# Attention with selected blocks and a routed expert layer: tile 0 of the experts moved ahead of the last output chunk, routing steps moved by one tile, two projection rows moved ahead of the last scores

## Chip, cores and metric

One core of one Trainium2 chip runs the whole kernel. The metric is the device time of one execution in microseconds (us); the time before is the median of three runs.

## The reference, cut to what matters

```python
x = x + attn(layernorm(x), Wq, Wk, Wv, Wg, Wo)      # 8 sequences of 512 rows, width 512, 16 heads of 128
x = x + ffn(layernorm(x), W_r, b_r, W1, b1, W2, b2)

# attn, per head: q, k (rotated) and v; three softmaxes over the same scores:
#   block means (blocks of 64), the causal rows of the selected blocks (8 of 8), a window of 64
o = o_cmp * g_cmp + o_slc * g_slc + o_swa * g_swa;   return o @ Wo
# ffn, per sequence: the 128 rows with the largest weight = x @ W_r + b_r (K = 0.125 * 1024)
h = gelu(x[top] @ W1 + b1);   blk = h @ W2 + b2      # hidden width 2048
out[top] = blk * weight[top] (0 for the row at the threshold);   other rows: x itself
```

Every matrix product is done in three passes of 32-bit matmuls: each operand is split into a high part (written in the reduced fp32r form) and a low part (what is left), and hi*hi, hi*lo and lo*hi are added up in PSUM.

## The kernel before, in words

Each engine has a program of its own, and semaphores tie them together. The order in which an engine does things is written out by hand; nothing is scheduled by a planner. PE is TensorE, ACT ScalarE, DVE VectorE, POOL GpSimd; SP only issues DMAs.

**Attention** (`attend`). A unit `u` is one head of one sequence; there are U = 128, counted from 0. In the body of unit `u`, PE projects its q and k (L650), computes the scores of unit u-1 (L693), transposes the probabilities of unit u-2 (L707), projects values (L663) and multiplies the transposed probabilities with values (L728). ACT copies PSUM to SBUF and takes high parts and exponentials; DVE masks, sums and mixes, and takes low parts (`values_low`, L932; `pt_low`, L902); POOL rotates q and k and takes their low parts (L608). After the last unit two short bodies follow: `body(PAIRS, 0, 0)` with the last scores, and `body(PAIRS, 0, 1)` with the last transposes. The transposed probabilities go to three PSUM banks in three groups (`pt_bank`).

**Output projection** (`Chunks`). Heads are taken in four chunks of four for each sequence b: `chunks.product(pe, b, k, rows)` multiplies chunk k with Wo (L1132); a row is one block of 128 sequence rows, and has 12 matmuls of 128x512. ACT makes a chunk's high part `o_hi`, POOL its low part `o_lo` in one instruction of 128x2048 (`low`, L1113). At the end of attention, the rows of chunks (0, 0) and (0, 1) are interleaved by hand with the two short bodies, and row 3 of chunk (0, 0) needs the bank that ACT frees with `output_out` (L795). ACT also takes the high parts of Wo (`high_wo`, L1088).

**Routing** (`project_and_route`, `batches`). While PE runs the chunks of sequence b+1, DVE and ACT do the second layernorm of sequence b and find its 128 rows: x1 = x + product (L1420), mean and variance (L1423 to L1429), the root on ACT (L1300), z2 (L1446), the router weight (L1453, L1456), a diagonal `diag` (L1464) that PE turns into a row (L1370), counts and the selection (L1472 to L1484), slots (PE L1379, L1380), a one-hot matrix (L1497) and the list `info` of chosen rows (PE L1387, copied by ACT in L1317). POOL then fetches the chosen rows of z2 by an indirect DMA (`fetch_z`, L1220), and PE transposes them (`turn_rows`, L1228). SP stores the rest x1 in four pieces (L1272) after DVE's `base` step (L1503).

**Experts** (`experts`). The hidden width is cut into 16 tiles f, and the sequences into two groups of four, so there are tiles n = 0 to 31. For a tile, SP loads two weight blocks (`load`, L1567 and L1568), ACT takes their high parts (`high`, L1637), POOL their low parts (`low`, L1592), PE computes the hidden tile (`hidden`, L1674, 12 matmuls), ACT applies gelu (L1642) and takes its high part (L1644), DVE its low part `hid_lo` (L1717), and PE multiplies it with W2 (L1693, 12 matmuls; `product` below). Weights have three buffers, the hidden tile two. In `step(n)` PE runs hidden(n+1) and then the product of tile n. Tiles 0 to 5 (`EARLY` = 6) are put between the routing steps of the last sequence, which has no chunks to run beside it, by the calls `first(n)` in each engine's `body(b, more)`. In the tiles 8 to 11 POOL also fetches four sequences' output rows (`fetch`), and `rows` is cleared by one memset of DVE (L1739).

Of the kernel before, what the change touches and what calls it, by code (L numbers as in the profile page):

```python
# [16 lines left out]
P = 128  # L17
# [14 lines left out]
PTOFF = [0, 512, 896, 1152]  # L32
# [364 lines left out]
def attend(nc, phase, banks, m, gates, gates_full, xt_hi, xt_lo, weights, rope_d, misc_d, o_dram, gates_dram, chunks):  # L397
# [60 lines left out]
    def pt_bank(u, g):  # L458

        if isinstance(u, int) and u >= U:  # L460
            return banks[((6, 5, 7), (0, 1, 2))[u - U][g]]
        return banks[(6, 5, 4)[g]]

# [181 lines left out]
    def tensor(pe):  # L645
# [22 lines left out]
        def body(p, k, j, project=True, score=True, end=True):  # L668
# [27 lines left out]
            if end:  # L696
# [4 lines left out]
                for g, js in enumerate(((0,), (1,), (2, 3))):  # L701
# [9 lines left out]
            if project:  # L711
                pe.wait_ge(weights.v_split, p * 2 + 2)
                if not begun:
                    pe.wait_ge(v_lo_done, u)
                project_values(b, s)
            if end:

                if not project:
                    pe.wait_ge(v_lo_done, min(u, U))
                n = 0  # L720
                for i in range(T):
# [5 lines left out]
                    for v, x in ((v_hi, pt_hi), (v_hi, pt_lo), (v_lo, pt_hi)):  # L727
                        last = nc.tensor.matmul(out_bank(u)[:, PTQ0[i]:N], v[:, slot, i % 2, :], x[:, PTOFF[i]:PTOFF[i] + w],  # L728
# [29 lines left out]
    def scalar(act):  # L758
# [14 lines left out]
        def pt_high(u, g):  # L773
            w = (512, 384, 384)[g]
            act.wait_ge(pt_ready, (u - 2) * 3 + g + 1)
            nc.scalar.activation(pt_hi[:, PTOFF[g]:PTOFF[g] + w], pt_bank(u, g)[:, 0:w], ACT.Copy).then_inc(pt_hi_done, 1)  # L776
# [35 lines left out]
        def body(p, k, j, project=True, score=True, end=True, values=True, output=True, split=False, first=False):  # L812
# [10 lines left out]
            if project:  # L823
                evacuate(u, 1)
            if first is not False:
# [50 lines left out]
        for n in range(10, H):  # L876
            chunks.high_wo(act, n)
# [4 lines left out]
    def vector(dve):  # L882
# [16 lines left out]
        def pt_low(u, g):  # L899
            w = (512, 384, 384)[g]  # L900
            dve.wait_ge(pt_hi_done, (u - 2) * 3 + g + 1)
            nc.vector.tensor_tensor(pt_lo[:, PTOFF[g]:PTOFF[g] + w], pt_bank(u, g)[:, 0:w],  # L902
                                    f32(pt_hi[:, PTOFF[g]:PTOFF[g] + w]), ALU.subtract).then_inc(pt_lo_done, 1)

# [128 lines left out]
class Chunks:  # L1033
# [107 lines left out]
def project_and_route(nc, at, chunks, attention, banks, m, late_d, x, wr, br, w1, b1, w2, b2, out):  # L1141
# [104 lines left out]
    with nc.Block() as block:  # L1246
# [41 lines left out]
        def _(act):  # L1288
# [5 lines left out]
            def body(b, more):  # L1294
                if more:
                    high(b + 1, 1)
                else:
                    first(0)
                act.wait_ge(step, b * NS + 9)
                nc.scalar.activation(sd[:], ve[:], ACT.Sqrt).then_inc(sd_ready, 1)  # L1300
                if not begun(b):
                    z_high(act, b - 1)
                    act.wait_ge(z_rows_loaded, b * 16)
# [9 lines left out]
                else:  # L1313
                    for f in range(1, EARLY):
# [7 lines left out]
            first, rest = ex_scalar(act)  # L1322
# [29 lines left out]
        def _(pe):  # L1352
# [3 lines left out]
            def body(b, more):  # L1356
# [5 lines left out]
                else:  # L1362
                    pe.wait_ge(x1_ready, B * T + 1)
                    first(0)
                    turn_rows(pe, b - 1)
                    first(1)
                    first(2)
# [6 lines left out]
                else:  # L1374
                    first(3)
                    first(4)
# [6 lines left out]
                else:  # L1383
                    first(5)
# [8 lines left out]
            first, rest = ex_tensor(pe)  # L1393
# [4 lines left out]
        def _(dve):  # L1398
            v = nc.vector

            def body(b, more):
# [9 lines left out]

                dve.wait_ge(x_loaded, b * 16 + 16)
# [17 lines left out]
                if not more:  # L1430
                    first(0)
# [15 lines left out]
                if not more:  # L1447
                    first(1)
                dve.wait_ge(small_loaded, 64)
                for t in range(T):  # L1450
                    dve.wait_ge(z2_ready, b * T + t + 1)
# [15 lines left out]
                if not more:  # L1467
                    first(2)
# [306 lines left out]
```

## Time and profile before

| what | value |
|---|---|
| time of the kernel, median of three runs | 2373.87 us (2372.65 to 2376.27) |
| the profiled execution: its own time, and its span | 2379.06 us, span 2377.1 us |
| TensorE, matmuls busy | 2309.4 us, 97% of the span |
| DVE, POOL, ACT busy | 1844.1, 1633.4, 1489.1 us |
| mean granted clock of TensorE | 0.994 of full speed |

The profiled execution took 1.96 us more than its span, and 5.19 us more than the median. A busy share is a mean over stages; where TensorE waits is read stage by stage. The stages in the span: the first layernorm to 59, attention to about 1821, chunks and routing to about 2173, and the experts to the end.

### The profile page before, as it was taken

To read this page: it belongs to the slowest core of one execution; us is meant where nothing else is said; L and a number is where in the kernel's file an instruction comes from. 1 tells how busy PE (TensorE), PEld (TensorE's weight loads), DVE (VectorE), ACT (ScalarE), POOL (GpSimd) and SP (SyncE) were. 2 spreads that over 40 slices of the span, in tenths; PEclk is the share of its full clock that TensorE was granted. 3 is DMA by queue.
4 is the path that set the end of the run, shared out by engine and by line. 5 is a ranking of instruction groups with operands and counts; after the bars stand their busy time and mean duration, and the time that the engine had idled before them with its cause. 6 is when DMAs were issued, how large, how long until landed. Compare 5 with 4: busy or idle time off the path is not lost.

```text
span 2377.1 us, 42098 instructions
## 1 busy us (share of the span) xinstructions
PE 2309.4 (97%) x13200; PEld 2031.2 (85%) x13200; DVE 1844.1 (78%) x6091; ACT 1489.1 (63%) x4174; POOL 1633.4 (69%) x1273
## 2 busy tenths in 40 slices
PE   6899999999999999999999999999998999998998
PEld 5799899988988998999899898888887788886787
DVE  8589898988988898898989898888884665566511
ACT  6577777777777777777777777777773111113343
POOL 2677877787777778777877877787883444444554
PEclk9999999999999999999999999999999999999999
DMA  5222222222222222222222222223333444453332
GB/s 173 74 58 64 73 76 54 72 78 63 59 72 78 54 67 82 64 58 76 74 63 59 73 76 54 71 83 93 85 89 123 167 170 153 152 196 105 110 117 80
DMA packets 143601, 213.34 MB, mean 90 GB/s; under 512 B 15008, under 2 KB 53280, under 8 KB 143392
## 3 DMA queue, kind: packets, MB, share of 16 engines
q1 hardware_dynamic: 137248, 196.17, 28.1%
q10 hardware_dynamic: 4224, 8.39, 0.9%
q0 software_dynamic: 1920, 6.24, 0.8%
q8 instruction: 101, 1.65, 0.3%
q14 instruction: 108, 0.88, 0.1%
HBM read 90.47 MB, written 53.22 MB: 60 GB/s over the span
## 4 chain that ended last, share of the span: by engine, by line
PE 66%; DVE 11%; POOL 9%; ACT 5%; DMA 3%; issue 2%; SPq 0%; POOLq 0%; ACTq 0%; DVEq 0%
PE bank L650 19%; PE bank L1132 13%; PE bank L663 10%; PE bank L693 7%; PE bank L728 7%; PE bank L707 4%; DMA s_swap<-s_full 3%; PE bank L1693 3%; PE bank L1674 3%; POOL s_full L600 3%; POOL s_swap L601 3%; POOL s_full L604 3%; DVE bank L892 1%; DVE pt_lo L902 1%; DVE shift L888 1%
## 5 line engine op out<-in xcount | busy, mean ns | idle before, releaser
L600 POOL TENSOR_TENSOR s_full<-s_full,rope 128x512 f32<-128x512 f32 x256 | 334.2, 1305 | 328.6 <-DMA s_swap<-s_full 328.3
L604 POOL TENSOR_TENSOR s_full<-s_full,s_swap 128x512 f32<-128x512 f32 x256 | 330.9, 1292 | 37.6 <-POOL s_swap L601 0.9
L601 POOL TENSOR_TENSOR s_swap<-s_swap,rope 128x512 f32<-128x512 f32 x256 | 330.9, 1293 | 0.0
L608 POOL TENSOR_TENSOR qk_lo<-s_full,qk_hi 128x512 fp32r<-128x512 f32 x256 | 326.3, 1294 | 0.0
L776 ACT ACTIVATE pt_hi<-bank 128x384 fp32r<-128x384 f32 (+1 forms) x384 | 174.4, 528 | 226.1 <-PE bank L707 226.1
L663 PE MATMUL bank<-wv_hi,xt_hi 128*128 128x256 f32 x1024 | 300.3, 293 | 0.0
L782 ACT ACTIVATE bank<-bank,shift 128x512 f32<-128x512 f32 (+3 forms) x512 | 257.1, 502 | 57.7 <-DVE bank L892 57.4
L663 PE MATMUL bank<-wv_hi,xt_lo 128*128 128x256 f32 x1024 | 290.0, 283 | 0.0
L663 PE MATMUL bank<-wv_lo,xt_hi 128*128 128x256 f32 x1024 | 289.9, 283 | 0.0
L1113 POOL TENSOR_TENSOR o_lo<-o_raw,o_hi 128x2048 fp32r<-128x2048 f32 x31 | 144.3, 4654 | 212.0 <-ACT o_hi L1292 185.5
L892 DVE TENSOR_REDUCE bank<-bank 128x8 f32<-128x512 f32 (+3 forms) x512 | 253.1, 494 | 0.0
L888 DVE TENSOR_REDUCE shift<-bank 128x1 f32<-128x512 f32 (+3 forms) x512 | 246.2, 481 | 0.0
L910 DVE SCALAR_TENSOR_TENSOR bank<-bank,coef,cb 128x192 f32<-128x192 f32 (+1 forms) x512 | 195.4, 405 | 55.0 <-ACT probs L801 55.0
L788 ACT ACTIVATE win<-win,shift 128x192 f32<-128x192 f32 (+1 forms) x512 | 225.6, 441 | 0.0
L771 ACT ACTIVATE qk_hi<-s_full 128x512 fp32r<-128x512 f32 x256 | 161.4, 630 | 91.1 <-POOL s_full L604 86.9
L902 DVE TENSOR_TENSOR pt_lo<-bank,pt_hi 128x384 fp32r<-128x384 f32 (+1 forms) x384 | 206.9, 594 | 8.4 <-ACT pt_hi L776 8.4
L650 PE MATMUL bank<-xt_hi,wq_hi 128*128 128x512 f32 x512 | 207.9, 406 | 0.8 <-PEq L201 0.8
L1132 PE MATMUL bank<-wo_hi,o_hi 128*128 128x512 f32 x512 | 205.2, 401 | 1.7 <-ACT s_swap L795 1.6
L650 PE MATMUL bank<-xt_hi,wq_lo 128*128 128x512 f32 x512 | 200.4, 391 | 0.0
L1132 PE MATMUL bank<-wo_hi,o_lo 128*128 128x512 f32 x512 | 200.4, 391 | 0.0
L1132 PE MATMUL bank<-wo_lo,o_hi 128*128 128x512 f32 x512 | 200.0, 391 | 0.0
L650 PE MATMUL bank<-xt_hi,wk_hi 128*128 128x512 f32 x512 | 199.2, 389 | 0.0
(190 smaller groups left out, 6899.1 us busy)
## 6 DMA issues: line engine op xcount, KB each, us to landing
s_swap<-s_full SPq DMA_DIRECT2D x512, 128.0 KB, 2.3
o_scratch<-s_swap SPq DMA_DIRECT2D x128, 256.0 KB, 2.0
o_raw<-o_scratch SPq DMA_DIRECT2D x32, 1024.0 KB, 5.4
w_raw<-in_L_ffn_W SPq DMA_DIRECT2D x64, 256.0 KB, 2.9
xin<-in_L_attn_x SPq DMA_DIRECT2D x14, 1024.0 KB, 5.5
z_scratch<-z ACTq DMA_DIRECT2D x8, 1024.0 KB, 4.3
out<-x SPq DMA_DIRECT2D x32, 256.0 KB, 2.1
wq_raw<-in_L_attn_Wq SPq DMA_DIRECT2D x16, 256.0 KB, 3.0
```

The lines of the kernel that those rows point to most:

```text
L600: nc.gpsimd.tensor_tensor(s_full[k][:], s_full[k][:], rope[:, 0, :], ALU.mult).then_inc(cos_done[k], 1)
L601: nc.gpsimd.tensor_tensor(s_swap[k][:], s_swap[k][:], rope[:, 1, :], ALU.mult).then_inc(sin_done[k], 1)
L604: nc.gpsimd.tensor_tensor(s_full[k][:], s_full[k][:], s_swap[k][:], ALU.add).then_inc(roped[k], 1)
L608: nc.gpsimd.tensor_tensor(qk_lo[k][:], s_full[k][:], f32(qk_hi[k][:]), ALU.subtract).then_inc(lo_done[k], 1)
L650: last = nc.tensor.matmul(banks[QK_BANK[k]][:, :], w[k][s][:, c, :], v[:, b, c, :], start=(n == 0), stop=(n == 3 * C - 1))
L663: last = nc.tensor.matmul(out, x[:, b, c, at:at + P], w[:, c, :], start=(n == 0), stop=(n == 3 * C - 1), skip_group_check=True)
L782: nc.scalar.activation(n, n, ACT.Exp, bias=shift1[:, t:t + 1], scale=-1.0, accum_out=sums[:, 1, t:t + 1]).then_inc(exp_row, 1)
L788: nc.scalar.activation(win[:, t, lo:], win[:, t, lo:], ACT.Exp, bias=shift2[:, t:t + 1], scale=-1.0, accum_out=sums[:, 2, t:t + 1]).then_i ...
L888: nc.vector.tensor_reduce(shift1[:, t:t + 1], n[:, 0:(t + 1) * P], AX.X, ALU.min)
L892: nc.vector.reduce_sum(sc[:, t, 0:nb], n[:, 0:nb * BS].rearrange("p (n s) -> p n s", s=BS), AX.X).then_inc(row_read, 1)
L902: nc.vector.tensor_tensor(pt_lo[:, PTOFF[g]:PTOFF[g] + w], pt_bank(u, g)[:, 0:w], f32(pt_hi[:, PTOFF[g]:PTOFF[g] + w]), ALU.subtract).then ...
L1132: last = self.nc.tensor.matmul(self.bank(b, t)[:, :], o[k % 2][:, g, t * P:(t + 1) * P], w[:, k * self.G + g, :], start=(k == 0 and n == 0 ...
```

## The change

It has four parts. At the end of attention, row 1 of chunk (0, 0) comes before the last scores, the transposes of unit U use the banks 6, 7 and the free half of bank 1, and row 3 of chunk (0, 1) comes between the last transposes and the last output product; on ACT, the six `high_wo` come after the copy `output_out`. In `Chunks.low`, POOL's instruction of 128x2048 becomes four of 128x512, for every chunk. In the last sequence, hidden tile 0 comes before the last chunk, DVE's memset comes at the start, and each tile's work on DVE and ACT stands at another place between the routing steps, with PE's hidden tile now a call of its own. `fetch` moves from the tiles 8 to 11 to the tiles 9 to 12. Cut to its core:

```diff
     def pt_bank(u, g):
         if isinstance(u, int) and u >= U:
-            return banks[((6, 5, 7), (0, 1, 2))[u - U][g]]
+            return (banks[6], banks[7], banks[1][:, 2 * P:])[g] if u == U else banks[g]
...
+                    if not project and g == 1:
+                        pe.wait_ge(v_lo_done, min(u, U))
...
         pe.wait_ge(evacuated[0], U)
         chunks.product(pe, 0, 0, rows=(0,))
-        pe.wait_ge(v_lo_done, U)
+        pe.wait_ge(evacuated[1], U)
+        chunks.product(pe, 0, 0, rows=(1,))
         body(PAIRS, 0, 0, project=False)
-        chunks.product(pe, 0, 0, rows=(1, 2))
+        chunks.product(pe, 0, 0, rows=(2,))
         pe.wait_ge(out_evacuated, U)
         chunks.product(pe, 0, 0, rows=(3,))
-        chunks.product(pe, 0, 1)
-        body(PAIRS, 0, 1, project=False, score=False)
+        chunks.product(pe, 0, 1, rows=(0, 1, 2))
+        body(PAIRS, 0, 1, project=False, score=False, between=lambda: chunks.product(pe, 0, 1, rows=(3,)))
...
     def low(self, pool, b, k):
-        self.nc.gpsimd.tensor_tensor(self.o_lo[k % 2][:], self.o_raw[k % 2][:], f32(self.o_hi[k % 2][:]),
-                                     ALU.subtract).then_inc(self.lo_split, 1)
+        for g in range(self.G):
+            last = self.nc.gpsimd.tensor_tensor(self.o_lo[k % 2][:, g], self.o_raw[k % 2][:, g], f32(self.o_hi[k % 2][:, g]), ALU.subtract)
+        last.then_inc(self.lo_split, 1)
...
                 else:
                     first(0)
+                    first(1)
                 act.wait_ge(step, b * NS + 9)
                 nc.scalar.activation(sd[:], ve[:], ACT.Sqrt).then_inc(sd_ready, 1)
+                if not more:
+                    weights_high(3)
...
+                if not more:
+                    first(2)
...
                 else:
-                    for f in range(1, EARLY):
+                    weights_high(4)
+                    for f in range(3, EARLY + 1):
                         first(f)
                 act.wait_ge(info_ready, b + 1)
...
                 else:
+                    hidden(1)
                     pe.wait_ge(x1_ready, B * T + 1)
-                    first(0)
+                    product(0)
                     turn_rows(pe, b - 1)
-                    first(1)
-                    first(2)
+                    hidden(2)
+                    product(1)
+                    hidden(3)
+                    product(2)
+                    hidden(4)
...
+                if more == "next":
+                    pe.wait_ge(zsel_lo_done, B // 2)
+                    hidden(0)
                 if more:
                     chunk(b + 1, 3)
+                else:
+                    product(5)
...
+                if not more:
+                    clear()
+                    dve.wait_ge(lo_split, B * K)
+                    first(0)
                 dve.wait_ge(x_loaded, b * 16 + 16)
...
                 if not more:
                     first(5)
+                    keep()
+                    first(6)
...
-            if 8 <= f < 8 + GB:
-                fetch(g * GB + f - 8)
+            if 9 <= f < 9 + GB:
+                fetch(g * GB + f - 9)
...
-        def body(n):
+        def body(n, ahead=True):
...
-            if n + 2 < NT:
+            if ahead and n + 2 < NT:
                 high(n + 2)
```

The first place is TensorE at the end of attention. L1132 and L1151 are rows of a chunk (12 matmuls, of which the first stands here), L693 and L708 the last scores, L707 and L724 transposes, L728 and L745 the output product. Before:

```order
L1132 MATMUL bank<-wo_hi,o_hi_953 128x512 [waits wo_lo_split,lo_split,q_evacuated]
...
L693 MATMUL bank<-qk_hi_965,qk_hi_964 128x128 [waits k_lo_done,probs_ready,q_lo_done,v_lo_done]
...
L707 MATMUL bank<-misc,probs 128x128 [waits far_mixed,probs_ready,out_evacuated]
...
L728 MATMUL bank<-pt_hi,v_hi 128x512 [waits pt_lo_done,pt_hi_done,v_lo_done]
...
L1132 MATMUL bank<-wo_hi,o_hi_953 128x512 [waits out_evacuated]
...
L1132 MATMUL bank<-wo_hi,o_hi_955 128x512 [waits wo_lo_split,lo_split]
```

And in the changed kernel:

```order
L1151 MATMUL bank<-wo_hi,o_hi_953 128x512 [waits wo_lo_split,lo_split,q_evacuated]
...
L1151 MATMUL bank<-wo_hi,o_hi_953 128x512 [waits k_evacuated]
...
L708 MATMUL bank<-qk_hi_965,qk_hi_964 128x128 [waits probs_ready,k_lo_done,q_lo_done]
...
L724 MATMUL bank<-misc,probs 128x128 [waits v_lo_done]
...
L1151 MATMUL bank<-wo_hi,o_hi_953 128x512 [waits out_evacuated]
...
L1151 MATMUL bank<-wo_hi,o_hi_955 128x512 [waits wo_lo_split,lo_split]
```

A second chunk row stands before the scores, and the wait for DVE's low values (`v_lo_done`) has moved from the scores to the second group of transposes.

The second place is ACT in the last sequence, at its copy of `info`. `w_hi_1017` and `w_hi_1020` belong to weight tile 7, `w_hi_1018` and `w_hi_1021` to tile 8; `w12_loaded2` is the landing of tile 8's load. Before:

```order
L1637 ACTIVATE w_hi_1017<-w_raw_1011 128x512 [waits hid_ready,w12_loaded1]
L1637 ACTIVATE w_hi_1020<-w_raw_1014 128x512 [waits step_done]
L1317 ACTIVATE info<-bank 128x2 [waits info_ready]
L1642 ACTIVATE hid_1029<-bank,b_sb 128x512 [waits hid_ready]
L1644 ACTIVATE hid_hi_1031<-hid_1029 128x512 [waits gelu_done]
L1637 ACTIVATE w_hi_1018<-w_raw_1012 128x512 [waits hid_ready,w12_loaded2]
L1637 ACTIVATE w_hi_1021<-w_raw_1015 128x512 [waits step_done]
```

And in the changed kernel:

```order
L1681 ACTIVATE w_hi_1017<-w_raw_1011 128x512 [waits hid_ready,w12_loaded1]
L1681 ACTIVATE w_hi_1020<-w_raw_1014 128x512 [waits step_done]
L1686 ACTIVATE hid_1029<-bank,b_sb 128x512 [waits hid_ready]
L1688 ACTIVATE hid_hi_1031<-hid_1029 128x512 [waits gelu_done]
L1681 ACTIVATE w_hi_1018<-w_raw_1012 128x512 [waits hid_ready,w12_loaded2]
L1681 ACTIVATE w_hi_1021<-w_raw_1015 128x512 [waits step_done]
L1343 ACTIVATE info<-bank 128x2 [waits info_ready]
```

The copy of `info` now stands behind the high parts of tile 8. On SP the load of tile 8 stands behind the four stores of the last x1 in both kernels, and on POOL `fetch_z` stands ahead of the low parts of tile 8 in both.

## Rows read from the trace of the kernel before

**Rows 1.** The page's first line.

```profile
span 2377.1 us, 42098 instructions
```

**Rows 2.** Waits of TensorE from 1781 us to the end: us, times, longest.

```profile
PE bank L1693 <- DVE hid_lo L1717: 9.9, 6, 4.0
PE bank L1370 <- DVE diag L1464: 4.3, 2, 2.3
PE bank L693 <- DVE v_lo L932: 3.8, 1, 3.8
PE bank L1132 <- ACT s_swap L795: 1.6, 1, 1.6
```

**Rows 3.** Three stretches: length, busy us by engine, granted clock, DMA share, GB/s.

```profile
1784.30:1820.70 36.40, 29.28 (x141) 24.59 (x141) 21.45 (x64) 17.74 (x43) 12.61 (x4) 0.95 0.22 73
1904.20:1950.50 46.30, 46.30 (x212) 38.12 (x211) 26.61 (x66) 8.54 (x7) 19.89 (x7) 1.00 0.48 164
2174.20:2233.50 59.30, 49.78 (x198) 38.68 (x199) 35.89 (x70) 22.24 (x36) 22.58 (x17) 0.91 0.28 93
```

**Rows 4.** Timeline of TensorE, end of attention: start, length, instruction, idle before.

```profile
1781.31 0.44 PE L1132 MATMUL bank<-wo_hi,o_hi 128*128 128x512 f32 x1
1788.09 0.47 PE L693 MATMUL bank<-qk_hi,qk_hi 128*128 128x128 f32 x1 [3.81 <-DVE v_lo L932]
1802.91 0.50 PE L1132 MATMUL bank<-wo_hi,o_hi 128*128 128x512 f32 x1 [1.63 <-ACT s_swap L795]
1816.64 1.25 PE L707 MATMUL bank<-misc,probs 128*128 128x128 f32 x10
1818.75 0.47 PE L728 MATMUL bank<-pt_hi,v_hi 128*128 128x512 f32 x1 [0.85 <-ACT pt_hi L776]
```

**Rows 5.** Timelines of POOL, DVE and ACT at the end of attention.

```profile
1783.40 2.52 POOL L608 TENSOR_TENSOR qk_lo<-s_full,qk_hi 128x512 fp32r<-128x512 f32 x2
1786.70 0.73 DVE L926 SCALAR_TENSOR_TENSOR probs<-win,coef,bank 128x192 f32<-128x192 f32 x2
1799.15 3.22 ACT L1088 ACTIVATE wo_hi<-wo_raw 128x512 fp32r<-128x512 f32 x6
1802.27 0.59 ACT L795 ACTIVATE s_swap<-bank 128x512 f32<-128x512 f32 x1
```

**Rows 6.** Timeline of TensorE in the last sequence's routing.

```profile
2174.20 0.50 PE L1674 MATMUL bank<-zsel_hi,w_hi 128*128 128x512 f32 x1 [0.85 <-DVE x L1420]
2198.16 0.77 PE L1693 MATMUL bank<-w_hi,hid_hi 128*128 128x512 f32 x1 [4.01 <-DVE hid_lo L1717]
2203.42 1.03 PE L1370 MATMUL bank<-diag,late 128*128 128x512 f32 x1
2233.55 0.40 PE L1674 MATMUL bank<-zsel_hi,w_hi 128*128 128x512 f32 x1
```

**Rows 7.** Timelines of DVE, SP, ACT and POOL around the load of tile 8.

```profile
2222.98 2.73 DVE L1503 SCALAR_TENSOR_TENSOR x<-b_all,wsel,x 128x512 f32<-128x512 f32 x4
2226.18 0.39 SPq L1567 DMA_DIRECT2D w_raw<-in_L_ffn_W  x1
2229.93 1.15 ACT L1637 ACTIVATE w_hi<-w_raw 128x512 fp32r<-128x512 f32 x2 [1.51 <-DMA w_raw<-in_L_ffn_W]
2163.96 1.11 POOL L1220 DMA_INDIRECT z_rows<-z_scratch,z_at  x1 [0.77 <-POOL z_at L1215]
```

**Rows 8.** Timelines of POOL and DVE where their instructions overlap.

```profile
1856.04 4.56 POOL L1113 TENSOR_TENSOR o_lo<-o_raw,o_hi 128x2048 fp32r<-128x2048 f32 x1 [6.66 <-ACT o_hi L1292]
1856.14 4.50 DVE L1456 TENSOR_SCALAR wcol<-wraw,br_all 128x4 f32<-128x4 f32 x1
2156.89 1.33 DVE L1497 TENSOR_SCALAR onehot<-late,slot_sb,sel 128x128 f32<-128x128 f32 x1
2253.08 5.04 POOL L1592 TENSOR_TENSOR w_lo<-w_raw,w_hi 128x512 fp32r<-128x512 f32 x4
2254.37 4.30 DVE L1717 TENSOR_TENSOR hid_lo<-hid,hid_hi 128x512 fp32r<-128x512 f32 x1 [3.56 <-ACT hid_hi L1644]
```

More of the change, by code:

```diff
@@ L31 @@
 E1W = 1280
-PTOFF = [0, 512, 896, 1152]
 PTQ0 = [0, 128, 256, 384]
@@ L666, in project_values, with body @@
             last.then_inc(projected[2], 1)
-        def body(p, k, j, project=True, score=True, end=True):
+        def body(p, k, j, project=True, score=True, end=True, between=None):
             u = unit(p, k, j)
@@ L824, in body @@
                 evacuate(u, 1)
+            if first == 2:
+                for n in range(10, H):
+                    chunks.high_wo(act, n)
             if first is not False:
@@ L1321, in _ @@
             attend_scalar(act)
-            first, rest = ex_scalar(act)
+            first, weights_high, rest = ex_scalar(act)
             high(1, 0)
@@ L1374, in body @@
                 else:
-                    first(3)
-                    first(4)
+                    product(3)
+                    hidden(5)
                 pe.wait_ge(sel_ready, b + 1)
@@ L1383, in body @@
                 else:
-                    first(5)
+                    product(4)
+                    hidden(6)
                 pe.wait_ge(onehot_ready, b * T + T)
@@ L1446, in body @@
                     v.tensor_scalar(z2[:, t], x1[:, t], mv[:, t, 0:1], y[:, t:t + 1], ALU.subtract, ALU.mult).then_inc(z2_ready, 1)
-                if not more:
-                    first(1)
                 dve.wait_ge(small_loaded, 64)
                 for t in range(T):
+                    if not more and t == 2:
+                        first(2)
                     dve.wait_ge(z2_ready, b * T + t + 1)
@@ L1467, in body @@
                 if not more:
-                    first(2)
+                    first(3)
                 dve.wait_ge(row_ready, b + 1)
                 for t in range(T):
+                    if not more and t == 2:
+                        first(4)
                     after()
@@ L1484, in body, with keep @@
                 v.tensor_tensor(selcum[:, 3:4], selcum[:, 2:3], sel[:, 2:3], ALU.add).then_inc(sel_ready, 1)
[L1485 to L1492 removed]
+                def keep():
+                    for t in range(T):
+                        v.scalar_tensor_tensor(out=x1[:, t], in0=z2[:, t], scalar=unsel[:, t:t + 1], in1=x1[:, t],
+                                               op0=ALU.mult, op1=ALU.add).then_inc(x1_kept, 1)
+                if more:
+                    keep()
                 dve.wait_ge(slot_ready, b + 1)
@@ L1657, in first @@
             else:
-                body(n)
+                body(n, ahead=n not in (1, 2))
         def rest():
             for g in range(NG):
-                tiles(g, body)
-        return first, rest
+                tiles(g, body, begun=EARLY + 1)
+        return first, high, rest
     def tensor(pe):
@@ L1699, in step @@
                 turn_rows(pe, B - 1)
-        def first(n):
-            if n == 0:
-                pe.wait_ge(zsel_lo_done, GB)
-                hidden(0)
-            step(n)
         def rest():
@@ L1709, in rest @@
                 tiles(g, step)
-        return first, rest
+        return hidden, product, rest
     def vector(dve):
```

60 lines of the change are left out of this document (32 added, 28 removed).

## The prediction

> **What bounds the kernel now.** I read the windows first, then TensorE's waits, then its timeline where the waits lie, and last the engines it waits for. In a looped sequence TensorE is busy for all of 46.30 us at a granted clock of 1.00 [rows 3]: there nothing but less TensorE work could help, and the change takes none away. Its pace follows from 60 matmuls of 128x512 between 1802.91 and 1816.64 [rows 4]: 13.73/60 = 0.229 us, so 2.75 for twelve (a chunk row, a hidden tile or a tile's product) and 11.0 for a chunk. Two stretches lie lower: the end of attention (29.28 busy of 36.40, clock 0.95) and the last sequence's routing (49.78 of 59.30, clock 0.91) [rows 3]. All the waits that matter are there, but for two of 4.3 together for `diag` [rows 2]. So the change can win only by these waits and by the low clock behind them.
>
> **End of attention.** Row 0 of chunk (0, 0) starts at 1781.31 and is done 2.75 later, at 1784.1; then TensorE idles 3.81 for DVE's low values, and the scores start at 1788.09 [rows 4]. With row 1 put in between it is busy until 1786.8. What the scores still need is there by then: POOL's low parts end at 1783.40+2.52 = 1785.92, and the last probabilities at 1786.70+0.73 = 1787.43 [rows 5], which only the last of the four score blocks needs. I take 1787.0, 1.1 earlier. The scores also ran slow: a mean clock of 0.95 over 36.4 us is 0.05x36.4/0.5 = 3.6 us at the lower level (1.2 GHz), which costs 1.8; I put 1.2 of it to the scores, which follow the long wait.
>
> Next late is ACT. Row 3 starts at 1802.91 behind ACT's copy, which stands behind six `high_wo`: 1799.15+3.22, then 0.59 [rows 4, 5]. In the change the copy comes first, where `high_wo` began, and that point moves with the scores by 1.1+1.2: 1796.85, copy done at 1797.45, row 3 at 1797.5. Gain 5.4. TensorE then still waits some 1.5 for the copy. The displaced `high_wo` ends near 1802; DVE's eight low parts of 0.6 follow it by 1805, and chunk 2, which needs them, starts near 1814: that cover is 9 us wide, and without it each us late would cost one. The moved row of chunk (0, 1) fills the wait of 0.85 at 1818.75 [rows 4] and its slow restart: 1.0. Together **6.4**; 5.2 if the scores stay slow, 7.9 if TensorE rather than ACT sets row 3.
>
> **POOL's low part in four pieces.** In sequence 0 DVE's `wcol`, a 128x4 instruction, took 4.50 and ended at 1860.64, with POOL's `o_lo` (1856.04+4.56 = 1860.60) [rows 8]: DVE stood still until POOL's instruction was over. `diag`, two steps later, made TensorE wait 2.3 there, and 2.0 in sequence 6 (4.3 less 2.3) [rows 2]. Four pieces take 5.04 [rows 8], 0.5 more than one. Whether DVE gets in between two pieces is shown both ways: a one-hot step waited through one (1.33), a `hid_lo` sat out three more (4.30 beside four `w_lo`) [rows 8]. The blocked steps here are TENSOR_SCALAR like the one-hot step, so I take one piece per instruction. In sequence 6 the root and mean before it are then done about 0.4 sooner, and `diag` is over before POOL's next low part catches it: **2.0** (bounds -0.5, the longer low part with no way in, and 2.0). In sequence 0 six such steps meet POOL; about 0.9 of the 2.3 stays, and the low part of chunk (1, 0), which ends just as TensorE comes for it, costs up to 0.5: **1.0** (bounds -1.1 and 2.3). The other five sequences keep their pace: their `diag` was not waited for.
>
> The Trainium skill, "SBUF — State Buffer", section "Who interferes with whom", says that whichever of VectorE and GpSimd starts first holds the shared port pair for its whole instruction, and that the other fully blocks. `wcol` agrees (4.50 beside 4.56, [rows 8]). By that rule alone a wait is never longer than one piece, and both terms would come out at 3.0 to 4.0 together; the `hid_lo` of 4.30 differs, and the measurement decides, so the case without a way in is a rival below.
>
> **Last sequence.** From 2173.35 (2174.20 less its wait of 0.85) to the start of hidden tile 8 at 2233.55 TensorE takes 60.2 [rows 6]. The work in it: 15 groups of 12 matmuls, 180x0.229 = 41.2, and 18 small ones. The looped sequence has 192 large and 20 small in 46.30 [rows 3], so 20 small are 2.3 and 18 are 2.1. That is 43.3, and 16.9 are lost: 10.3 to waits (0.85 and nearly all of the 9.9 for `hid_lo` [rows 2]) and the rest to the low clock; after the wait of 4.01 twelve matmuls took 2203.42-2198.16 = 5.26 instead of 2.75 [rows 6].
>
> In the changed order hidden(0) is TensorE's before the last chunk, and each hidden tile leads its product by one link, so ACT's gelu and DVE's `hid_lo` lie beside a tile's 5.5 us of matmuls. I go through it link by link with durations like these: products 0 and 1 find their `hid_lo`; product 2 comes near DVE's z2 and may wait 0.7; the slots may wait 0.6. Small waits 1.3 (0 to 4: DVE's TENSOR_TENSOR steps can be held by a pair of `w_lo`, 2.5 each).
>
> A new wait comes at tile 8. ACT's copy of `info` now stands behind tile 8's high parts, which wait for a load that SP issues behind the four stores of x1, and POOL's `fetch_z` waits for `info` ahead of tile 8's low parts. Everything behind the copy on ACT (gelu 7) and behind `fetch_z` on POOL waits too. Counted from the start of DVE's `base`: load issued 2226.18-2222.98 = 3.20 later, first high part 2229.93-2226.18 = 3.75 after that, both high parts 1.15 [rows 7], copy 0.2, addresses about 1.25 with the 0.77 between them, indirect DMA 1.11 [rows 7], first low part 1.26: 11.9. `base` stands behind the `hid_lo` of tile 6, which comes three steps of about 0.6 (gelu, high, low; 0.59 [rows 5], 1.15/2 [rows 7]) after hidden(6): 1.9. So hidden(8) can start 13.8 after the end of hidden(6). TensorE's work in between is the `info` matmuls (0.5), product 5, hidden 7 and product 6: 8.8. The wait is **5.0**. Before, the copy of `info` stood ahead of that load and nothing waited here. Behind a wait of that length the clock was low before [rows 6]: 2.0 more (0 to 2.5).
>
> So 16.9 becomes 1.3+5.0+2.0 = 8.3, a gain of **8.6** (bounds 4 and 16). DVE's memset of 3.5 us, moved to the start, lies beside the last chunk's 11.0; were it late, x1 would be late by what goes over. `fetch` one tile later keeps POOL's amount per tile. After hidden(8) the remaining 143.5 us (2377.1-2233.55, [rows 1, 6]) are the same.
>
> **Sum.** 6.4 + 2.0 + 1.0 + 8.6 = 18.0. The profiled execution took 2379.06 for its span of 2377.1 [rows 1] and becomes 2361.1. The median of the runs is 5.19 below it, so the forecast is 2373.87-18.0 = **2355.9**.
>
> **Rivals.** *No wait at tile 8*: the load lands sooner, or POOL's row fetch is short. For it speaks that SP is idle before the stores; against, that three waits in a row hang on it. It gives 5.0+2.0 more: 2348.9. *DVE gets no way in between the pieces*, as `hid_lo` did not: the terms of 2.0 and 1.0 become -0.5 and -1.1, so 2360.5. *The pieces cost in each looped sequence*: `diag`'s four steps each behind a piece, a TensorE wait as long as the known ones (2.3) five times, 11.5: 2367.4. Against it: those sequences have no such wait today, and POOL's next low part begins after `diag`. *Gains eaten*: the wait at tile 8 grows by 14 to 20, because `base` is late: within 0.2% of before. *Slower*: TensorE's clock stays low after the wait at tile 8. A us of work at the lower level costs one more; equality is at 18.0 us of work so slowed, that is 36 us of the 143.5 left, and slower by more than 0.2% at 45 us, 2378.6 and above. Against it: over all of the 59.3 us the clock's mean was 0.91 [rows 3], about 10.7 us low, in four spells.
>
> **Numbers.** Within 0.2% (4.7 us) is what a measurement here cannot tell from no change. Chances: forecast 0.60 (own range 2352 to 2360), no wait at tile 8 0.12, no way in 0.13, costs in each sequence 0.06, gains eaten 0.04, slower 0.05. Faster 0.91, same 0.04, slower 0.05. The range takes in the first three and goes on to their bounds: 2346 to 2364.
>
> **What would show it.** Right: scores start directly behind two chunk rows at full pace; the copy of `out` precedes `high_wo`; no `diag` wait above 1; a TensorE wait of 4 to 6 before hidden(8), with ACT's `info` just behind tile 8's high parts. Wrong: a `diag` wait in the loop, DVE steps of 4 to 5 us beside four pieces, waits above 1 for `hid_lo` 1 to 6, or a low clock that outlasts tile 9.

## The result, and the profile after

The changed kernel takes 2358.09 us (median of 6 runs, 2355.04 to 2359.03), the kernel before in the same rounds 2373.68 (6 runs, 2371.25 to 2376.27): a ratio of 0.993, 95% interval 0.9918 to 0.9941, or 15.6 us less by the medians. The forecast was 2355.9. The profiled execution took 2358.98. That is 20.1 less than the profiled one of before; why 20.1 and not 15.6 is taken up below.

The page's first line, and the view of TensorE's waits from 1770 on (line and releaser: us in total, times, longest), of the changed kernel:

```profile
span 2356.3 us, 42191 instructions
...
PE bank L1718 <- POOL w_lo L1636: 5.4, 1, 5.4
PE bank L1151 <- ACT s_swap L813: 1.2, 1, 1.2
PE bank L745 <- ACT pt_hi L794: 0.8, 1, 0.8
PE bank L1400 <- DVE diag L1504: 0.6, 1, 0.6
PE bank L1151 <- POOL o_lo L1132: 0.3, 1, 0.3
PE bank L1740 <- DVE hid_lo L1758: 0.2, 1, 0.2
```

Against [rows 2] the 9.9 for `hid_lo` has become 0.2, the 4.3 for `diag` 0.6, and the 3.8 for `v_lo` is gone, as is the 0.85 ahead of the last sequence's first hidden tile [rows 6]. A single new one stands at the top: 5.4 for tile 8's `w_lo`.

Three stretches of the changed kernel in the windows view (columns as in [rows 3]): the end of attention, tile 8's hidden product, and all behind it:

```profile
1780.55:1812.95 32.40, 30.31 (x154) 25.49 (x154) 23.43 (x76) 20.50 (x55) 15.97 (x12) 1.00 0.24 82
...
2210.74:2216.03 5.29, 5.29 (x13) 4.13 (x13) 0.00 (x0) 0.00 (x0) 4.39 (x6) 0.50 0.45 145
2216.03:2356.30 140.27, 132.78 (x581) 108.38 (x579) 22.75 (x33) 57.62 (x93) 75.86 (x74) 0.99 0.33 104
```

From row 0 of chunk (0, 0) to chunk 2 it is 32.40, where before it was 1820.69-1781.31 = 39.38: 7.0 less, and at a clock of 1.00. Tile 8's twelve matmuls ran at a granted clock of 0.50, the 1.2 GHz level, for 5.29 instead of 2.75. What stands behind them took 140.27, against 140.85 in the kernel before.

The timeline at the end of attention (TensorE: first score, row 3 of chunk (0, 0)), and of the chain to tile 8 on all engines, in order of time:

```profile
1786.07 0.22 PE L708 MATMUL bank<-qk_hi,qk_hi 128*128 128x128 f32 x1
...
1796.23 0.50 PE L1151 MATMUL bank<-wo_hi,o_hi 128*128 128x512 f32 x1 [1.24 <-ACT s_swap L813]
...
2198.21 2.73 DVE L1547 SCALAR_TENSOR_TENSOR x<-b_all,wsel,x 128x512 f32<-128x512 f32 x4
...
2198.99 2.32 SPq L1291 DMA_DIRECT2D out<-x  x4
2201.41 0.39 SPq L1611 DMA_DIRECT2D w_raw<-in_L_ffn_W  x1
...
2205.23 1.15 ACT L1681 ACTIVATE w_hi<-w_raw 128x512 fp32r<-128x512 f32 x2 [7.66 <-DMA w_raw<-in_L_ffn_W]
2206.28 0.15 ACT L1343 ACTIVATE info<-bank 128x2 f32<-128x2 f32 x1
...
2206.52 0.22 POOL L1232 TENSOR_SCALAR z_away<-info 128x1 f32<-128x1 f32 x1 [11.10 <-ACT info L1343]
...
2207.76 1.62 POOL L1239 DMA_INDIRECT z_rows<-z_scratch,z_at  x1 [0.77 <-POOL z_at L1234]
2209.41 4.95 POOL L1636 TENSOR_TENSOR w_lo<-w_raw,w_hi 128x512 fp32r<-128x512 f32 x4
...
2210.74 0.80 PE L1718 MATMUL bank<-zsel_hi,w_hi 128*128 128x512 f32 x1 [5.42 <-POOL w_lo L1636]
```

The chain is read from top to bottom: `base` starts, its stores go out on SP, only then the load of tile 8; ACT stands 7.66 for it, then does both high parts and the copy of `info`; POOL has stood 11.10 for that copy, fetches the rows, and only then makes the low part. Each link waits for the one above, and TensorE for the last.

### The profile page after: what moved, and what is told of

It reads as the page before. It is cut to its first block, busy times and chain, and to the rows that moved or that the text cites. A ratio compares the mean times of both kernels' runs of the same rounds, so it can differ in the third digit from the quotient of the medians.

```text
span 2356.3 us, 42191 instructions
## 1 busy us (share of the span) xinstructions
PE 2304.2 (98%) x13200; PEld 2029.6 (86%) x13200; DVE 1832.6 (78%) x6091; ACT 1490.8 (63%) x4174; POOL 1643.2 (70%) x1366
## 4 chain that ended last, share of the span: by engine, by line
PE 72%; DVE 8%; POOL 8%; ACT 4%; DMA 3%; issue 1%; SPq 0%; POOLq 0%; ACTq 0%; DVEq 0%
PE bank L665 21%; PE bank L1151 14%; PE bank L678 11%; PE bank L708 8%; PE bank L745 7%; PE bank L724 4%; PE bank L1718 3%; PE bank L1740 3%; DMA s_swap<-s_full 3%; POOL s_full L619 2%; POOL s_full L615 2%; POOL s_swap L616 2%; DVE bank L911 1%; DVE pt_lo L921 1%; DVE shift L907 1%
## 5 line engine op out<-in xcount | busy, mean ns | idle before, releaser
L1132 POOL TENSOR_TENSOR o_lo<-o_raw,o_hi 128x512 fp32r<-128x512 f32 x124 | 157.4, 1301 | 186.9 <-ACT o_hi L1311 168.0
L1151 PE MATMUL bank<-wo_hi,o_hi 128*128 128x512 f32 x512 | 204.6, 400 | 1.5 <-ACT s_swap L813 1.2
L1151 PE MATMUL bank<-wo_hi,o_lo 128*128 128x512 f32 x512 | 199.7, 390 | 0.0
L1151 PE MATMUL bank<-wo_lo,o_hi 128*128 128x512 f32 x512 | 199.3, 389 | 0.0
```

What stands on the lines that cost most here:

```text
L1151: last = self.nc.tensor.matmul(self.bank(b, t)[:, :], o[k % 2][:, g, t * P:(t + 1) * P], w[:, k * self.G + g, :], start=(k == 0 and n == 0 ...
```

## The experiments

Ratios are to the kernel before, timed in the same rounds on the same chip (its median there: 2375.68 for the first four, 2376.53 for the next four, 2377.59 for the last four). Those medians differ, so two kernels of different rounds are compared by their ratios, or row by row in their profiles.

**One part at a time.** The kernel before with the end of attention alone:

```diff
-        pe.wait_ge(v_lo_done, U)
+        pe.wait_ge(evacuated[1], U)
+        chunks.product(pe, 0, 0, rows=(1,))
         body(PAIRS, 0, 0, project=False)
-        chunks.product(pe, 0, 0, rows=(1, 2))
+        chunks.product(pe, 0, 0, rows=(2,))
...
+            if first == 2:
+                for n in range(10, H):
+                    chunks.high_wo(act, n)
...
```

> The kernel before with only the end of attention changed (PT groups, two chunk rows ahead of the last scores, the copy of out ahead of high_wo, row 3 of chunk (0,1) ahead of the out product). Theory 1, that the parts act apart and each by its own waits: 6.4 to 7.0 us faster, about 2367, with the 3.81 wait for v_lo gone, and the diag waits of 2.3 and 2.0 and the hid_lo waits of 9.9 as before. Rival, that what is won here is given back in the chunk loop, because chunk (1,0) or sequence 0's routing then comes sooner than its operands: 3 us faster or less, with a new TensorE wait between 1810 and 1860.

Measured: 2368.53, ratio 0.9969 (0.9959 to 0.9979), 7.2 less by medians; row 0 to chunk 2 takes 32.39, and behind it both `diag` waits still stand at 4.3 together. Theory 1.

With POOL's low part in four pieces alone:

```diff
-        self.nc.gpsimd.tensor_tensor(self.o_lo[k % 2][:], self.o_raw[k % 2][:], f32(self.o_hi[k % 2][:]),
-                                     ALU.subtract).then_inc(self.lo_split, 1)
+        for g in range(self.G):
+            last = self.nc.gpsimd.tensor_tensor(self.o_lo[k % 2][:, g], self.o_raw[k % 2][:, g], f32(self.o_hi[k % 2][:, g]), ALU.subtract)
+        last.then_inc(self.lo_split, 1)
```

> The kernel before with only POOL's low part of a chunk in four pieces. Theory 1, DVE's TENSOR_SCALAR steps get in one per piece: the diag waits fall from 4.3 together to below 1, 3 to 4 us faster, about 2370. Rival, no way in between pieces: the diag waits stay above 4 and the kernel is 0 to 2 us slower, 2374 to 2376. Second rival, the pieces cost in each looped sequence: slower by up to 11.

Measured: 2373.17, ratio 0.9991 (0.9982 to 1.0000), 2.5 less by medians and 2.1 by the ratio, which is hardly clear of nothing. No `diag` wait is left, but a wait of 0.7 for `o_lo` is new. Theory 1 in kind; the size is below its 3 to 4.

With the last sequence alone (`fetch` one tile later and the early memset are part of it; no run tries these two by themselves):

```diff
+                    hidden(1)
                     pe.wait_ge(x1_ready, B * T + 1)
-                    first(0)
+                    product(0)
                     turn_rows(pe, b - 1)
-                    first(1)
-                    first(2)
+                    hidden(2)
+                    product(1)
...
+                if more == "next":
+                    pe.wait_ge(zsel_lo_done, B // 2)
+                    hidden(0)
```

> The kernel before with only the last sequence's links changed (hidden(0) ahead of the last chunk, each hidden tile a link ahead of its product, loads and high parts to match, the memset early); POOL's low part in one piece, attention as before. Theory 1, its gain is its own: 7 to 8.6 us faster, 2365 to 2367, with a TensorE wait of 5 to 6 for tile 8's w_lo, and the diag wait of 2.0 in sequence 6 and 2.3 in sequence 0 still there. Rival, that the links need the pieces too (wcol and diag of the last sequences sit behind a whole low part): less than 5 faster, with a wait above 1 for diag or hid_lo after 2140.

Measured: 2369.87, ratio 0.9982 (0.9973 to 0.9991), 5.8 less by medians and 4.3 by the ratio. The tile-8 wait is 5.2 and the two `diag` waits stand; behind that of sequence 6, which ends at 2141.6, nothing is above 1 for `diag` or `hid_lo`. The mechanism is theory 1's; the gain is less than it expected, and by the ratio as small as the rival's.

The changed kernel with one piece again (the second diff, reversed):

> The changed kernel with POOL's low part of a chunk in one piece again. Theory 1: the diag waits of 2.3 and 2.0 come back and nothing else moves, 3 to 5 us slower than the changed kernel, 2361 to 2363. Rival, that the pieces do nothing for the time: 2358, with DVE's TENSOR_TENSOR steps as much faster as its TENSOR_SCALAR steps are slower.

Measured: 2362.78, ratio 0.9941 (0.9927 to 0.9954), 4.7 above the changed kernel's median, 2.6 by the two ratios; the waits of 2.3 and 2.0 are back, and in this profile a slow spell (work at the lower clock) that costs 1.5 to 1.7 stands behind each. The three parts alone sum to 7.2+2.5+5.8 = 15.5 by medians, and all together gave 15.6; by the ratios it is 7.4+2.1+4.3 = 13.8 against 16.6, each uncertain by 2 to 3. That the parts act apart fits the times, and is shown no closer than that.

**The wait at tile 8.** ACT's copy of `info` ahead of tile 8's high parts:

```diff
                 act.wait_ge(info_ready, b + 1)
...
+                if not more:
+                    weights_high(EARLY + 2)
...
-                body(n, ahead=n not in (1, 2))
+                body(n, ahead=n not in (1, 2, EARLY))
```

> The changed kernel with ACT's copy of info ahead of tile 8's high parts (tile 6's gelu and high part, info, then the high parts). Theory 1, the chain of the prediction (load behind the stores of x1, high parts, info, row fetch, low part): the fetch then lies in the time in which the load is awaited, and only load, high part and low part stay: tile 8's high part still begins at the load's landing (7.7 us of ACT's idle time, less the copy), the first low part 0.6 later and 1.25 long, so TensorE's wait falls from 5.4 to about 1.8, and the slow twelve behind it may stay or go: 3.6 to 6 us faster than the changed kernel, 2352 to 2354.5. Rival, the wait is the load's alone: it stays above 4.5. Second rival, it is the row fetch's alone: below 0.5, 8 faster.

Measured: 2354.18, ratio 0.9911 (0.9897 to 0.9924). Of that kernel's timeline:

```profile
2196.51 0.15 ACT L1343 ACTIVATE info<-bank 128x2 f32<-128x2 f32 x1
...
2198.81 1.49 POOL L1239 DMA_INDIRECT z_rows<-z_scratch,z_at  x1 [0.77 <-POOL z_at L1234]
...
2200.44 0.39 SPq L1613 DMA_DIRECT2D w_raw<-in_L_ffn_W  x1
...
2205.68 1.15 ACT L1683 ACTIVATE w_hi<-w_raw 128x512 fp32r<-128x512 f32 x2 [9.02 <-DMA w_raw<-in_L_ffn_W]
...
2207.71 0.51 PE L1720 MATMUL bank<-zsel_hi,w_hi 128*128 128x512 f32 x1 [3.36 <-POOL w_lo L1638]
```

The fetch now lies inside ACT's time of waiting, as theory 1 has it. The wait fell to 3.36 and not to 1.8, since this load took 2205.68-2200.44 = 5.24 from issue to use and in the changed kernel 2205.23-2201.41 = 3.82: the 1.4 that it came later are the difference (why it took longer no run shows). The twelve behind took 2212.16-2207.71 = 4.45. Neither the load nor the fetch is the wait by itself.

Load 8 ahead of the stores of x1:

```diff
-                    for f in range(1, EARLY + 2):
+                    for f in range(1, EARLY + 3):
...
-            tiles(0, load, begun=EARLY + 2)
+            tiles(0, load, begun=EARLY + 3)
```

> The changed kernel with SP's load of tile 8 issued ahead of the four stores of x1; ACT's and POOL's order as it is. Theory 1: the load lands before 2190, the high parts go at 2197.5 and 2200 (the second behind product 5), info at 2200.5, the row fetch is done by 2203.6 and the first low part by 2204.9, before TensorE comes at 2205.3: no wait, no slow twelve, 7 to 8 us faster than the changed kernel, 2350 to 2351. Rival, the row fetch bounds it (info late anyway): a wait of 2 or more stays. Second rival, that the clock falls in this place without a wait: 5.4 faster only, hidden(8) still at half pace.

Measured: 2348.70, ratio 0.9885 (0.9870 to 0.9900), faster than both kernels; against the changed kernel 9.4 by medians, 10.7 by the ratios. All of its waits from 1770 on, and the window of tile 8's hidden product:

```profile
PE bank L1151 <- ACT s_swap L813: 1.2, 1, 1.2
PE bank L745 <- ACT pt_hi L794: 0.9, 1, 0.9
PE bank L1151 <- POOL o_lo L1132: 0.8, 1, 0.8
PE bank L1740 <- DVE hid_lo L1758: 0.2, 1, 0.2
```

```profile
2203.28:2208.76 5.48, 5.48 (x26) 4.51 (x25) 1.83 (x2) 3.00 (x5) 3.97 (x5) 1.00 0.64 218
```

No wait and no slow spell: 24 large matmuls in 5.48 at a clock of 1.00. From chunk 2 to tile 8 the profile is 5.9 shorter than the changed kernel's (391.93 against 397.79) and from tile 8 to 9 another 2.6 (5.48 against 8.10): 8.5. Of the rest, 1.6 lies ahead of row 0 of chunk (0, 0), in attention, which the edit does not touch. Theory 1; the second rival falls, since without the wait the clock does not fall there.

Both together:

> The changed kernel with both: info ahead of tile 8's high parts, and load 8 ahead of the stores of x1. Theory 1: nothing more than with the load alone, since that already leaves no wait: 2350 to 2351, TensorE without a wait above 0.5 from hidden(0) on. Rival, that each takes away half: some 3 us better than either alone.

Measured: 2349.41, ratio 0.9890 (0.9874 to 0.9905), no wait at tile 8: nothing more to win there. A `diag` wait of 1.8 stood in sequence 0, where the load alone had none; see the pieces.

The kernel before, profiled again:

> The kernel before once more, for its profile. Theory 1, that the first profiled execution was a long one (2379.06 against a median of 2373.87) because TensorE's clock fell to half behind waits of 2.3 to 4 us that have no such effect in other executions: this one is shorter, near 2375, with 0 to 2 of the three slow spells (sequence 0's diag, product 1 or 2 of the last sequence) at another place or gone. Rival, that the profile makes any execution longer by 5: 2379 again with the same spells.

Measured: 2380.24, so theory 1 fails: the execution was not shorter. Its spells are the same only in part. From `diag` to `diag` behind the first wait it took 48.07, and product 2 was again 4.0 late, but the twelve behind that wait took 4.34 and not 5.26; and sequence 6's `diag` wait of 1.97, which nothing followed in the first profile, had a slow spell of 1.6 behind it. From that `diag` to hidden 0, in the first profile of before and in the second:

```profile
2143.57:2174.20 30.63, 29.79 (x134) 24.17 (x134) 16.13 (x33) 5.57 (x7) 11.14 (x8) 1.00 0.34 112
```

```profile
2144.57:2176.81 32.24, 31.39 (x134) 25.30 (x135) 16.14 (x33) 5.56 (x7) 11.15 (x8) 0.95 0.32 102
```

The rival's number came out for this kernel, but as a rule it fails: the profile of the first experiment took 2367.63, below its own median. What the profiles do show is that the same code has shorter and longer forms. Behind the same `diag` wait of 2.34 the window from one `diag` to the next is, before and in the first experiment:

```profile
1861.73:1909.75 48.02, 48.02 (x211) 39.39 (x211) 26.71 (x65) 8.53 (x7) 17.63 (x7) 0.96 0.45 159
```

```profile
1854.67:1901.09 46.42, 46.42 (x210) 38.25 (x211) 26.71 (x65) 8.54 (x7) 17.63 (x7) 1.00 0.47 165
```

The same work, at 0.96 and at 1.00: 1.6 us. In the last sequence, unchanged in both, the two differ by more. Timeline of POOL and DVE around product 2, first of before, then of the first experiment:

```profile
2188.10 6.39 POOL L1592 TENSOR_TENSOR w_lo<-w_raw,w_hi 128x512 fp32r<-128x512 f32 x4 [6.30 <-ACT w_hi L1637]
...
2193.49 1.54 DVE L1453 CUSTOM_DVE_ANT_0 junk<-z,wr_all 128x512 f32<-128x512 f32 x1
...
2196.86 1.15 DVE L1717 TENSOR_TENSOR hid_lo<-hid,hid_hi 128x512 fp32r<-128x512 f32 x1
```

```profile
2179.42 4.65 POOL L1610 TENSOR_TENSOR w_lo<-w_raw,w_hi 128x512 fp32r<-128x512 f32 x3 [6.30 <-ACT w_hi L1655]
2184.84 1.77 POOL L1610 TENSOR_TENSOR w_lo<-w_raw,w_hi 128x512 fp32r<-128x512 f32 x1 [0.77 <-ACT w_hi L1655]
...
2184.77 0.69 DVE L1471 CUSTOM_DVE_ANT_0 junk<-z,wr_all 128x512 f32<-128x512 f32 x1
...
2188.20 0.68 DVE L1735 TENSOR_TENSOR hid_lo<-hid,hid_hi 128x512 fp32r<-128x512 f32 x1
2189.03 0.47 PE L1711 MATMUL bank<-w_hi,hid_hi 128*128 128x512 f32 x1 [1.96 <-DVE hid_lo L1735]
```

In the second, product 1 ran at a low clock (0.65 in 2179.70 to 2183.89), so the high part that waits for its end came late, POOL paused for 0.77, and DVE's fourth step slipped in at 0.69 instead of 1.54: product 2 waited 1.96 and not 4.01 [rows 6]. From hidden 0 to hidden 8 that makes 56.01 instead of 59.35, with product 2 itself at full pace (2.83 instead of 5.26). Two more profiles have the same code there: the second of before took 57.90, and that of the pieces alone 57.59, where product 1 was slow too (4.23), POOL paused for 0.74 and product 2 waited 2.16.

**The pieces.** On the kernel with load 8 first, eight and two pieces:

```diff
         for g in range(self.G):
-            last = self.nc.gpsimd.tensor_tensor(self.o_lo[k % 2][:, g], self.o_raw[k % 2][:, g], f32(self.o_hi[k % 2][:, g]), ALU.subtract)
+            for c in (slice(0, N // 2), slice(N // 2, N)):
+                last = self.nc.gpsimd.tensor_tensor(self.o_lo[k % 2][:, g, c], self.o_raw[k % 2][:, g, c], f32(self.o_hi[k % 2][:, g, c]), ALU.subtract)
```

```diff
-        for g in range(self.G):
+        for g in (slice(0, 2), slice(2, 4)):
```

> The kernel with load 8 ahead of the stores, and POOL's low part of a chunk in eight pieces (half a head each). Theory 1, each of DVE's TENSOR_SCALAR steps sits out one piece: ve takes about 0.65 instead of 1.10, the four diag steps at most 2.6 together wherever POOL begins, so TensorE never waits for diag in the loop; the low part takes 5.2 to 5.5 instead of 5.04 and TensorE's wait for o_lo in sequence 0 grows by as much: 2348 to 2350 against 2348.7. Rival, that DVE sits out several short pieces: ve and diag as long as with four pieces, a diag wait of 0.6 to 1.8.

> The kernel with load 8 ahead of the stores, and POOL's low part of a chunk in two pieces (two heads each). Theory 1, one step per piece: where a diag step meets POOL it takes 2.3 to 2.5, with at most two of the four so long; a diag wait of 0 to 1.9 in sequence 0, none in sequence 6; 2348 to 2351. Rival, that only pieces as short as one head help: the waits of 2.3 and 2.0 of one piece come back, 2352 to 2354.

Measured: eight pieces 2348.44, ratio 0.9877 (0.9861 to 0.9894), the low part 5.60 long, `ve` 0.67, no `diag` wait, 1.1 for `o_lo`. Two pieces: 2350.78, ratio 0.9885 (0.9869 to 0.9902), `ve` 0.95, one `yy` 1.86, a `diag` wait of 1.8 in sequence 0 and none in sequence 6. The times can't be told from those of four pieces; the steps can: each sits out the rest of one piece. From sequence 0 to the last sequence's first steps (1820 to 2175), every DVE step that `o_lo` held up in the nine profiles with pieces ended 0.02 to 0.28 behind the end of one piece; so a step's length also tells when it came (`ve` 0.95 beside pieces of 2.4, 1.03 beside pieces of 1.26). That `diag` itself gets through eight faster was not met, as POOL began behind it.

What the pieces do is clearest in sequence 6. POOL and DVE there with one piece, then with four (the changed kernel):

```profile
2118.39 4.61 POOL L1131 TENSOR_TENSOR o_lo<-o_raw,o_hi 128x2048 fp32r<-128x2048 f32 x1 [4.93 <-ACT o_hi L1310]
2130.17 4.56 POOL L1131 TENSOR_TENSOR o_lo<-o_raw,o_hi 128x2048 fp32r<-128x2048 f32 x1 [7.17 <-ACT o_hi L1310]
...
2119.91 3.12 DVE L1468 TENSOR_SCALAR ve<-mv 128x4 f32<-128x4 f32 x1
...
2129.80 5.21 DVE L1503 TENSOR_SCALAR diag<-misc,wcol 128x128 f32<-128x128 f32 x4
```

```profile
2115.99 5.02 POOL L1132 TENSOR_TENSOR o_lo<-o_raw,o_hi 128x512 fp32r<-128x512 f32 x4 [4.51 <-ACT o_hi L1311]
2127.77 5.02 POOL L1132 TENSOR_TENSOR o_lo<-o_raw,o_hi 128x512 fp32r<-128x512 f32 x4 [6.75 <-ACT o_hi L1311]
...
2117.51 1.03 DVE L1469 TENSOR_SCALAR ve<-mv 128x4 f32<-128x4 f32 x1
...
2119.83 1.21 DVE L1477 TENSOR_TENSOR yy<-yy,ve 128x4 f32<-128x4 f32 x1
...
2126.96 0.88 DVE L1504 TENSOR_SCALAR diag<-misc,wcol 128x128 f32<-128x128 f32 x4
```

POOL's two low parts lie 11.78 apart in both. With one piece `ve` is blocked to its end (3.12) and `diag` starts 11.41 behind the first low part: its third step meets the next one and takes 4.62, and the four take 5.21. With four pieces `ve` costs 1.03, two `yy` cost 1.6 more, and `diag` starts 10.97 behind: 0.44 earlier, it is over as POOL begins. In sequence 0 that race is open. The kernel with both edits shows it lost:

```profile
1845.60 4.98 POOL L1132 TENSOR_TENSOR o_lo<-o_raw,o_hi 128x512 fp32r<-128x512 f32 x4 [6.21 <-ACT o_hi L1311]
...
1845.70 4.98 DVE L1506 TENSOR_SCALAR diag<-misc,wcol 128x128 f32<-128x128 f32 x4
```

POOL began 0.1 before `diag`, each of four steps sat out one of four pieces, and TensorE waited 1.8. Four steps against four pieces are as long as one whole low part; what pieces win they win by letting the steps ahead through. The same wait of 1.8 stands in sequence 0 of both kernels of the next part.

**The end of attention, two halves.** On the kernel with load 8 first, `high_wo` ahead of the copy of `out` again:

```diff
-            if first == 2:
-                for n in range(10, H):
-                    chunks.high_wo(act, n)
...
+        for n in range(10, H):
+            chunks.high_wo(act, n)
         body(PAIRS, 0, 1, project=False, score=False, values=False, first=2)
```

> The kernel with load 8 ahead of the stores, and ACT's six high_wo ahead of its copy of out again. Theory 1, ACT's copy sets the start of row 3 of chunk (0,0): it comes 3.2 later, TensorE's wait for s_swap grows from 1.2 to about 4.4 and may slow the twelve behind it: 3.2 to 5 us slower, 2352 to 2354. Rival, TensorE sets it: same time within 1 us.

Measured: 2354.15, ratio 0.9900 (0.9884 to 0.9917): 5.5 slower than with the load alone by medians, 3.6 by the ratios. Its wait for the copy, and the window from row 0 to chunk 2:

```profile
PE bank L1150 <- ACT s_swap L813: 4.3, 1, 4.3
...
1778.55:1815.47 36.92, 31.73 (x155) 26.53 (x154) 23.25 (x75) 20.48 (x55) 15.15 (x12) 0.95 0.21 72
```

36.92 instead of 32.42: the copy sets row 3, 3.1 by the wait and 1.4 by the pace behind it. The `diag` wait of 1.8 in sequence 0 adds 1.3 to its profile.

And, with ACT's order as changed, row 1 behind the last scores again:

```diff
-        pe.wait_ge(evacuated[1], U)
-        chunks.product(pe, 0, 0, rows=(1,))
         body(PAIRS, 0, 0, project=False)
-        chunks.product(pe, 0, 0, rows=(2,))
+        pe.wait_ge(evacuated[1], U)
+        chunks.product(pe, 0, 0, rows=(1, 2))
```

> The kernel with load 8 ahead of the stores, and row 1 of chunk (0,0) behind the last scores again (the scores no longer wait for v_lo). Theory 1, TensorE is what counts: it idles some 1.9 ahead of the scores for POOL's low parts, and the moved row fills the wait of 1.2 ahead of row 3 instead: 0.5 to 2 us slower, 2349 to 2351. Rival, ACT's copy sets row 3: the scores and with them the copy come about 0.9 sooner, and the kernel is 0 to 0.9 faster.

Measured: 2352.24, ratio 0.9895 (0.9879 to 0.9912): 3.5 slower by medians, 2.4 by the ratios, more than either theory expected. Its longest wait:

```profile
PE bank L708 <- POOL qk_lo L623: 1.8, 1, 1.8
```

TensorE waits 1.8 for POOL's `qk_lo` and none for `s_swap`; row 0 to chunk 2 is 33.43, 1.0 longer, theory 1. The `diag` wait of 1.8 adds 1.3 to the profile here too, and another 1.1 lies ahead of row 0, which the edit does not touch. Of the 7.0, the order on ACT is 4.5 and the row ahead of the scores 1.0, each taken back by itself; the other 1.5 (scores that no longer wait for `v_lo`, the later row of chunk (0, 1)) was not tried apart.

## Why the prediction was right, point by point

The time of 2358.09 lies in the stated 2352 to 2360, and each of the three places changed in the way that was forecast. The sizes were off in both directions; that the sum came out nearer than its terms is in part luck.

- **End of attention**, 6.4 forecast: 7.0 by the rows, 7.2 alone by medians. The scores came 5.52 behind row 0 at full pace (two rows of 2.75), row 3 behind a wait of 1.24 for the copy where 1.5 was forecast.
- **Pieces**, 2.0 + 1.0 forecast: 2.1 to 2.5 alone, 2.6 to 4.7 on top of the other two. In sequence 6 it is the forecast's own 0.4 that decides. In sequence 0, 0.6 was left where 0.9 was forecast, but not as reckoned: of the six steps that were to meet POOL only three, all of `diag`, did, and a margin of tenths makes the wait 0 to 1.8 over the profiles. The sum had no term for the slow spell of 1.6 behind sequence 0's `diag` wait; with it the two profiles differ by 5.6 from chunk 2 to the last sequence. The rival without a way in falls, and so does the one of a cost in each sequence: 46.34 from `diag` to `diag` in sequences 1 to 5, with pieces and without.
- **Last sequence**, the chain to tile 8: from `base` to the first low part 12.5 where 11.9 was forecast (the indirect DMA took 1.62, not 1.11); the wait 5.42 for 5.0; the low clock 2.6 for 2.0. The two edits that each cut the chain at one link moved the wait as the chain says, from 5.42 to 3.36 and to none.
- **The term that was mis-sized** is the 8.6 of the last sequence, at both ends. The 16.9 lost before were read from one execution, in which product 2 waited 4.01 and was slow behind it; the four profiles with that code lose 16.9, 15.5, 15.1 and, in the first experiment, 16.9-(59.35-56.01) = 13.6. And what is left is 10.1 and not 8.3: 5.4 of wait, 2.6 of low clock and 2.1 of small losses where 1.3 was forecast. So the gain is 6.8 between the two profiles and 3.5 against the shortest of the four; alone the part gave 4.3 to 5.8.
- **The sum** of 18.0 was for the profiled execution. There 20.1 came, 20.8 of the span: 7.0, 5.6 and 6.8 for the three places, and 1.4 ahead of row 0 and behind tile 9, where nothing was forecast. From the median the 18.0 was taken unchanged, and the median moved by 15.6. It fits that the 5.2 by which the profiled execution of before was longer lay where the change removes it: against the first experiment's profile it loses 1.6 more behind the first `diag` wait and 3.3 more in the last sequence. This is argued and not shown, since the median runs have no profile, and the second profile of before was as long with its spells at other places.
- **Still open**: why the clock falls behind a wait of 2.0 or 2.3 in one execution and not in another, and how often the unprofiled runs of before (2370.5 to 2380.7) take the long forms; they leave no trace.

## What to carry to other kernels

When a load, a copy and a fetch are queued in order on three engines, each behind the others' work, the wait is their chain's, and here the first link was the place to cut it: one load issued ahead of four stores gave 8.5, more than half of what the whole change had given. What it took away was a wait that the change itself had brought, by moving the copy behind work that waits for that load. Cutting an instruction that blocks another engine into pieces lets one short step through per piece; that helps steps ahead of a deadline, and does nothing for a run of as many steps as there are pieces. A gain sized on one profiled execution need not hold for the median: here the same unchanged stretch took 56.01 to 59.35 in four profiles. Profile the unchanged part twice, or in a variant, before subtracting.

## What the runs showed of the hardware

- Behind the same `diag` wait of 2.3 the next sequence took 47.95 to 48.07 in both profiles of before and in the changed kernel with one piece, and 46.42 and 46.43 in the first and third experiments. Behind sequence 6's wait of 1.97 a spell of 1.6 to 1.7 followed in the second profile of before and in the changed kernel with one piece, and none in three other profiles; behind a wait of 1.8 in sequence 0 none followed in four (46.41 to 46.44). Behind the longer waits at tile 8 (3.4 to 5.4) the clock fell each time: tile 8's work was 1.7 to 2.6 longer.
- A lower clock can save time: in the first two experiments a slow product 1 (4.19 and 4.23 instead of 2.83) let POOL pause, and the next wait was about half as long (1.96 and 2.16 for 4.01).
- Each DVE step that POOL's `o_lo` blocked in the loop came through after one piece: `ve` (TENSOR_SCALAR) in at most 0.67, 1.10 and 0.95 with eight, four and two pieces, `yy` (TENSOR_TENSOR) in 0.66, 1.2 and 1.86. `hid_lo` beside `w_lo` is the exception, and more than once: in the kernel before, the 4.30 of [rows 8] follows four of 1.98 to 2.30 that each sat out two pieces, while in the changed kernel one came through between two (1.77). Why was not tried.
- The Trainium skill ("SBUF — State Buffer", section "Who interferes with whom") says that, where a VectorE and a GpSimd instruction contend, the first starter holds the shared port pair for its whole instruction. The steps in the loop agree with it piece by piece (0.02 to 0.28 behind the end of one piece); the `hid_lo` that sat out several back-to-back pieces show that the one that waits need not get in at the next end.
